# A graph kernel with groups of 17 tiles, its message halves split between ScalarE and GpSimd, and its copies, banks and turns rearranged

## The edit

A group has 17 tiles, so there are 48 groups in place of 51, and the nodes of a group's window start at `first_node(g)`. In setup ScalarE copies the products and makes their high halves, the bias is a further row of the matmul, and x's last rows are loaded ahead of the edges. In ranking VectorE makes 10 rank columns of a group and ScalarE 7, and VectorE's are made by another instruction. In the message stage ScalarE copies the turned sources first, from one bank (bank 0) instead of two, and makes the high half of each message, which GpSimd made; GpSimd makes the low half alone. The two sum matmuls of a tile are one of 128 columns, whose halves VectorE adds to z. The adjacency chunks go round three banks, and a block's overflow batch stands ahead of its last regular batch at the latest. In the layers the product leaves PSUM as two fp16 halves, and two fp16 matmuls replace each f32 one.

```diff
@@ -29,21 +29,26 @@
-G = 16
+G = 17
 NG = -(-T // G)
 TP = NG * G
 W = 96
-STEP = 62
-BEFORE = 16
+STEP = 66
+SPELL = 16
+BEFORE = 15
 SLOTS = NJ + 2
-NEXT_FROM = 58
+NEXT_FROM = 53
 SEEN = BEFORE + NP
 UP = 32.0
+def first_node(g):
+    return STEP * g - g // SPELL
+
+
 def over_blocks(g):
-    first = STEP * g // P
-    return [first, first + 1] if STEP * g % P >= NEXT_FROM else [first]
+    first = first_node(g) // P
+    return [first, first + 1] if first_node(g) % P >= NEXT_FROM else [first]
 OVER = [[g for g in range(NG) if a in over_blocks(g)] for a in range(NJ)]
@@ -60,10 +65,10 @@
     out = []
     over = [(g, NG + k, False) for k, g in enumerate(OVER[a])]
     for g0 in range(0, NG, BT):
-        out.append([(g, g, True) for g in range(g0, min(NG, g0 + BT))])
-        if over and over[-1][0] < g0 + BT:
+        if over and (g0 + BT >= NG or over[-1][0] < g0):
             out.append(over)
             over = []
+        out.append([(g, g, True) for g in range(g0, min(NG, g0 + BT))])
     return out
@@ -88,9 +93,9 @@
     out = []
     for c, (d0, nd) in enumerate(CHUNKS):
-        n0, n1 = max(d0, STEP * g - BEFORE, 0), min(d0 + nd, STEP * g - BEFORE + W)
+        n0, n1 = max(d0, first_node(g) - BEFORE, 0), min(d0 + nd, first_node(g) - BEFORE + W)
         if n0 < n1:
-            out.append((c, n0 - d0, n0 - STEP * g + BEFORE, n1 - n0))
+            out.append((c, n0 - d0, n0 - first_node(g) + BEFORE, n1 - n0))
     return out
@@ -121,6 +126,9 @@
 STREAMED = (NC - 1) * (NQ - len(RESIDENT))
 RING = 3
 ACC = [0, 1, 2, 0, 1, 2, 3]
+
+CHUNK_BANK = (1, 5, 6)
+LAST_AT = 2 * C
 TURN = [4, 5, 6, 4, 5, 6, 7]
 TOP_AT = (NC - 1) * NJ * 2 * CHUNK
@@ -136,7 +144,7 @@
 UNSCALE = 1.0 / (W_UP * A_HI * H_UP)
 EULER = 2.718281828459045
-BY_DVE = 8
+BY_DVE = 10
 DEEP = 3
@@ -349,10 +358,10 @@
         def _(sp):
             sp.dma_start(z_acc[:, 0:NJ - 1, :], x_d[0:N - TOP, :].rearrange("(j p) c -> p j c", p=P)).then_inc(x_loaded, 16)
+            sp.wait_ge(pads_ready, 2)
+            sp.dma_start(z_acc[0:TOP, NJ - 1, :], x_d[N - TOP:N, :]).then_inc(x_loaded, 16)
             for dram, tile in ((src_d, src_row_i), (dst_d, dst_row_i), (ew_d, w_row)):
                 sp.dma_start(tile[0:TQ], dram[0:FULL].rearrange("(a q p) -> q a p", q=TQ, p=P)).then_inc(edges_loaded, 16)
-            sp.wait_ge(pads_ready, 2)
-            sp.dma_start(z_acc[0:TOP, NJ - 1, :], x_d[N - TOP:N, :]).then_inc(x_loaded, 16)
             for n, dram in enumerate((src_d, dst_d, ew_d)):
                 sp.dma_start(tail_cols[n][0:TAIL], dram[FULL:E].rearrange("(p o) -> p o", o=1)).then_inc(tails_loaded, 16)
             sp.dma_start(w_nat[0:C, :], w_d).then_inc(w_loaded, 16)
@@ -367,7 +376,7 @@
             sp.wait_ge(pq_stored, 48)
             for g in range(NG):
                 w0 = BEFORE if g == 0 else 0
-                sp.dma_start(q_window[w0:W, g, :], q16_d[STEP * g + w0:STEP * g + W, :]).then_inc(windows_loaded, 16)
+                sp.dma_start(q_window[w0:W, g, :], q16_d[first_node(g) + w0:first_node(g) + W, :]).then_inc(windows_loaded, 16)
             for k in range(NG // 3):
@@ -436,7 +445,7 @@
             nc.gpsimd.iota(iota_sq, pattern=[[1, P]], base=0, channel_multiplier=-1).then_inc(iotas_ready, 1)
             nc.gpsimd.iota(part_i, pattern=[[1, 1]], base=0, channel_multiplier=1).then_inc(iotas_ready, 1)
             nc.gpsimd.iota(iota_fold, pattern=[[1, C]], base=0, channel_multiplier=-1).then_inc(iotas_ready, 1)
-            nc.gpsimd.iota(group_i[:, 0, :], pattern=[[STEP, NG]], base=0, channel_multiplier=0).then_inc(iotas_ready, 1)
+            nc.gpsimd.iota(group_i[:, 0, :], pattern=[[STEP * SPELL - 1, NG // SPELL], [STEP, SPELL]], base=0, channel_multiplier=0).then_inc(iotas_ready, 1)
             for g in range(NG):
@@ -569,10 +578,6 @@
             for n, (a, tiles) in enumerate(BATCHES):
                 nt = len(tiles)
                 whole_msg = msg[n % DEEP][:, 0:nt * C].rearrange("p (t c) -> p t c", c=C)
-                pool.wait_ge(msg_done, n + 1)
-                if n >= DEEP:
-                    pool.wait_ge(batch_added, n - DEEP + 1)
-                nc.gpsimd.tensor_copy(msg16[n % DEEP][:, 0:nt, 0:C], whole_msg).then_inc(msg_hi_ready, 1)
                 pool.wait_ge(msg_hi_ready, n + 1)
                 nc.gpsimd.tensor_tensor(msg16[n % DEEP][:, 0:nt, C:2 * C], whole_msg, msg16[n % DEEP][:, 0:nt, 0:C],
                                         ALU.subtract).then_inc(msg_ready, 1)
@@ -595,6 +600,20 @@
         @block.scalar
         def _(act):
+
+
+            for c in range(NC):
+                d0, nb = c * CHUNK, BLOCKS[c]
+                act.wait_ge(h0_turned, c + 1)
+                nc.scalar.activation(h0t[0:C, d0:d0 + nb * P], ps[4 + c % 2][0:C, 0:nb * P], ACT.Copy).then_inc(h0t_copied, 1)
+            for c in range(NC):
+                j0, nb = c * BPC, BLOCKS[c]
+                act.wait_ge(pq_made, c + 1)
+                nc.scalar.activation(pq[:, j0:j0 + nb, :], ps[6 + c % 2][:, 0:nb * 2 * C].rearrange("p (j c) -> p j c", c=2 * C),
+                                     ACT.Copy).then_inc(pq_copied, 1)
+            act.wait_ge(pq_copied, NC)
+            nc.scalar.activation(q16[:, :, 0:C], pq[:, :, C:2 * C], ACT.Copy, scale=UP).then_inc(pq_high, 1)
+            nc.scalar.activation(p_block[:, :, 0:C], pq[:, :, 0:C], ACT.Copy, scale=UP).then_inc(pq_high, 1)
             act.wait_ge(tables_ready, 1)
@@ -630,7 +649,7 @@
                 nd = CHUNKS[c][1]
                 at = c * 2 * CHUNK
-                bank = ps[5 + c % 2][:, 0:nd] if c < NC - 1 else ps[7][:, C:C + nd]
+                bank = ps[CHUNK_BANK[c % 3]][:, 0:nd] if c < NC - 1 else ps[7][:, LAST_AT:LAST_AT + nd]
                 if a >= 2:
                     act.wait_ge(line_stored[a % 2], 32 * (a // 2))
                 nc.scalar.activation(line16[a % 2][:, at:at + nd], bank, ACT.Copy, scale=A_HI).then_inc(chunk_hi, 1)
@@ -642,14 +661,18 @@
                         chunk_high(a, c)
                 if n < NB:
                     nt = len(BATCHES[n][1])
+                    act.wait_ge(turned_ready, n + 1)
+                    if n >= DEEP:
+                        act.wait_ge(batch_added, n - DEEP + 1)
+                    nc.scalar.activation(edge_src[n % DEEP][:, 0:nt, :], ps[0][:, 0:nt * P].rearrange("p (t b) -> p t b", b=P),
+                                         ACT.Copy).then_inc(src_out, 1)
                     act.wait_ge(pre_ready, n + 1)
                     if n >= DEEP:
                         act.wait_ge(msg_ready, n - DEEP + 1)
                     nc.scalar.activation(msg[n % DEEP][:, 0:nt * C], ps[4][:, 0:nt * C], ACT.Silu, scale=1.0 / UP).then_inc(msg_done, 1)
-                    if n >= DEEP:
-                        act.wait_ge(batch_added, n - DEEP + 1)
-                    nc.scalar.activation(edge_src[n % DEEP][:, 0:nt, :], ps[n % 2][:, 0:nt * P].rearrange("p (t b) -> p t b", b=P),
-                                         ACT.Copy).then_inc(src_out, 1)
+                    act.wait_ge(msg_done, n + 1)
+                    nc.scalar.activation(msg16[n % DEEP][:, 0:nt, 0:C], msg[n % DEEP][:, 0:nt * C].rearrange("p (t c) -> p t c", c=C),
+                                         ACT.Copy).then_inc(msg_hi_ready, 1)
                 for a, c in DONE_AT.get(n - 3, ()):
                     if c < NC - 1:
                         act.wait_ge(batch_added, n - 2)
@@ -659,6 +682,12 @@
             nc.scalar.activation(hh[0][0][:, :, 0:C], norm_c, ACT.Copy, scale=H_UP).then_inc(hi_ready, 1)
             act.wait_ge(hh_ready, NC)
             act.sem_inc(bank_free, NC)
+
+            def high_half(k, c, b):
+
+                nd = CHUNKS[c][1]
+                act.wait_ge(product_ready, k + 1)
+                nc.scalar.activation(turn_hi[b][:, 0:nd], ps[ACC[c]][:, 0:nd], ACT.Copy, scale=A_HI).then_inc(turn_hi_ready, 1)
             def new_values(i, r0, c):
@@ -669,14 +698,14 @@
                 w = BLOCKS[c] * C
                 r = ROWS[c]
-                act.wait_ge(product_ready, k + 1)
-                nc.scalar.activation(halves_sb[b][:, 0:nd], ps[ACC[c]][:, 0:nd], ACT.Copy,
-                                     scale=UNSCALE).then_inc(bank_free, 1)
-
+                if c < NC - 1:
+                    high_half(k, c, b)
                 act.wait_ge(turned, k + 1)
                 nc.scalar.activation(square[0:r, 0:w], ps[TURN[c]][0:r, 0:w], ACT.Square).then_inc(squared, 1)
                 act.wait_ge(eps_ready, k + 1)
                 nc.scalar.activation(n_tanh[b][0:r, 0:BLOCKS[c]], n_eps[b][0:r, 0:BLOCKS[c]], ACT.Tanh).then_inc(tanh_ready, 1)
+                if c == NC - 2:
+                    high_half(k + 1, NC - 1, 1 - b)
                 act.wait_ge(new_ready, k + 1)
                 nc.scalar.activation(hh[1 - r0 % 2][0][0:r, d0 // P:d0 // P + BLOCKS[c], 0:C],
@@ -746,6 +775,8 @@
             link(nc.vector.tensor_scalar(ident, iota_sq, 0.0, None, ALU.is_equal))
```

(97 more changed lines are left out.)

## The program it belongs to

```python
h = relu(layernorm(x))
e = concatenate((h[src], h[dst] - h[src]), axis=1)
m = silu(batchnorm(e @ W.T))
x = x + segment_sum(m, src, 3125)

H = relu(layernorm(x))
Z = weights[0] * H
for l in range(1, 11):
    H = segment_sum(edge_weight[:, None] * H[src], dst, 3125)
    n = norm(H, axis=1, keepdims=True)
    H = H / (n + 1e-8) * tanh(n + 1e-8)
    Z = Z + weights[l] * H
out = x + Z
```

## Where the time went without the edit

| what | us |
|---|---|
| median of 3 runs | 1801.78 (1799.32 to 1805.05) |
| profiled execution | 1802.28 |
| its span | 1800.7 |
| busy: TensorE / VectorE / ScalarE / GpSimd | 1523.3 / 1078.4 / 676.6 / 489.2 |
| x landed, by the chain of waits | 18.8 |
| first ranking operation of VectorE that the chain names | 87.2 |
| busy in 120 to 300 us (ranking): TensorE / VectorE / ScalarE | 119.7 / 180.0 / 154.1 |
| busy in 600 to 800 us (messages): TensorE / VectorE / ScalarE / GpSimd | 179.4 / 136.4 / 108.7 / 104.7 |
| busy in 1200 to 1600 us (layers): TensorE / VectorE / ScalarE | 399.8 / 168.9 / 57.4 |

### Its profile

How to read it: one execution, slowest core, us unless ns; L and a number is a source line. 1 busy time by engine, 2 the same in 40 slices (tenths; PEclk the granted TensorE clock), 3 DMA queues, 4 the chain that set the end, 5 groups by cost and what they waited for, 6 DMA issues and landing times.

```text
span 1800.7 us, 52182 instructions
## 1 busy us (share of the span) xinstructions
PE 1523.3 (85%) x20920; PEld 1085.4 (60%) x20920; DVE 1078.4 (60%) x3166; ACT 676.6 (38%) x1798; POOL 489.2 (27%) x913
## 2 busy tenths in 40 slices
PE   1376666588889889888998677999999999999996
PEld 1365555588888888888888633454554545545553
DVE  5799999566676676667766732443434434434334
ACT  0088888355555555555555400111111111111111
POOL 0055555255555555555555400000000000000000
PEclk9999999699999999999999989999999999999998
DMA  2300000454554554654644299988888888898884
GB/s 49 68 18 6 5 5 6 161 226 154 201 201 157 222 195 155 233 186 164 231 170 177 88 419 423 362 317 341 326 332 318 328 337 315 325 338 318 334 320 166
DMA packets 84884, 391.58 MB, mean 217 GB/s; under 512 B 31023, under 2 KB 34352, under 8 KB 53680
## 3 DMA queue, kind: packets, MB, share of 16 engines
q1 hardware_dynamic: 84656, 388.50, 57.4%
HBM read 344.53 MB, written 43.95 MB: 216 GB/s over the span
## 4 chain that ended last, share of the span: by engine, by line
PE 62%; DVE 16%; issue 9%; ACT 8%; DMA 4%; SPq 1%; ACTq 0%; POOL 0%; DVEq 0%; POOLq 0%
PE bank L1187 35%; PE bank L1136 4%; DVE arena L841 4%; DVE arena L900 4%; ACT arena L651 4%; ACT arena L636 3%; PE bank L1157 3%; DMA arena<-adjacency 3%; PE bank L1095 3%; PE bank L1134 3%; PE bank L1125 3%; PE bank L1096 2%; PE bank L1105 2%; PE bank L1140 2%; PE bank L1102 2%
## 5 line engine op out<-in xcount | busy, mean ns | idle before, releaser
L1187 PE MATMUL bank<-arena,hh_all 128*128 128x512 f16 (+1 forms) x3500 | 682.3, 353 | 33.1 <-ACTq L661 19.9
L1187 PEld LDWEIGHTS bank<-arena,hh_all 128*128 128x128 f16 x3500 | 308.2, 99 | 384.2 <-ACTq L661 20.2
L1136 PE MATMUL bank<-arena 128*128 128x96 f16 (+13 forms) x3190 | 266.8, 200 | 0.0
L982 DVE TENSOR_REDUCE n_sq<-square 128x4 f32<-128x256 f32 (+1 forms) x70 | 27.3, 390 | 393.1 <-ACT square L677 392.3
L648 ACT ACTIVATE arena<-bank 128x256 f32<-128x256 f32 (+1 forms) x350 | 132.1, 378 | 327.1 <-PE bank L1105 327.1
L936 DVE TENSOR_TENSOR arena<-bank,arena 128x384 f32<-128x384 f32 (+1 forms) x350 | 188.9, 540 | 96.8 <-PE bank L1096 96.2
L1125 PE MATMUL bank<-arena 128*128 128x64 f16 x2708 | 244.1, 192 | 0.4 <-POOL arena L577 0.3
L577 POOL TENSOR_TENSOR arena<-arena 128x256 f16<-128x256 f32 (+1 forms) x350 | 221.6, 633 | 27.9
L575 POOL CAST arena<-arena 128x256 f16<-128x256 f32 (+1 forms) x350 | 137.7, 393 | 317.6 <-ACT arena L648 312.3
L914 DVE TENSOR_SCALAR arena<-arena 128x1024 f16<-128x1024 f16 (+1 forms) x350 | 212.5, 607 | 10.9 <-DMA arena<-slot_rows 10.9
L1136 PEld LDWEIGHTS bank<-arena 128*128 128x128 f16 x3190 | 202.8, 97 | 18.0 <-issue 0.3
(11 more groups left out here) (174 smaller groups left out, 2451.1 us busy)
## 6 DMA issues: line engine op xcount, KB each, us to landing
arena<-adjacency SPq DMA_DIRECT2D x192, 1280.0 KB, 7.2
arena<-slot_rows SPq DMA_DIRECT2D x38, 1728.0 KB, 9.8
adjacency<-arena SPq DMA_DIRECT2D x25, 1536.0 KB, 5.9
arena<-slot_rows SPq DMA_DIRECT2D x10, 1760.0 KB, 11.8
arena<-slot_rows SPq DMA_DIRECT2D x2, 1696.0 KB, 9.2
slot_rows<-arena SPq DMA_DIRECT2D x79, 0.5 KB
arena<-q_halves SPq DMA_DIRECT2D x50, 24.0 KB, 1.8
p_rows<-hh_all SPq DMA_DIRECT2D x1, 800.0 KB, 5.3
```

The costliest lines, as they stand in the source:

```text
L1136: last = nc.tensor.matmul(bank, edges, edge_dst[n % DEEP][:, u, w0:w0 + wide, 1 - h], start=False, stop=False)
L1187: last = nc.tensor.matmul(ps[ACC[c]][:, 0:nd], hh[r0 % 2][part][:, j, :], a[:, part, :], start=(j == 0 and part == 0), stop=(j == NJ - 1 a ...
```

## Forecast, written ahead of the run

VectorE was taken to bound ranking, TensorE messages (ScalarE nearly the limit) and layers. Savings of 20 us in setup, 25 in ranking, 90 in messages and 30 in layers sum to 165, giving 1640 us, range 1590 to 1700.

## On the chip

The edit saved 5.4% of the run time.

The changed kernel takes 1705.7 us (1703.08 to 1706.03, 4 runs) against 1802.12 us of the kernel before, measured beside it: the ratio is 0.9462, with a 95% interval of 0.9444 to 0.9479. It is faster by 96 us, where 162 had been forecast; 1705.7 lies just above the range.

A forecast was written before the change was run, and what follows sets the result against it.

The forecast's parts named there:

- The main cause of the measured gain: Message stage: TensorE sets the pace; fewer tiles, a merged sum and a third bank bring it to 592 us, 90 saved.
- One 128-column sum instead of two of 64: Message stage: one 128-wide sum matmul for two 64-wide ones saves some 0.045 us a tile, 57 us.
- the three savings of the forecast: Message stage on TensorE: about 1276 tiles (682 to 643 us), the merged sum (57 us), the third bank (about 25 us).
- the 31 us: Message stage: saving held back because ScalarE, at 552 us with the cast, becomes nearly the limit; stage put at 592 us.
- the 25 us granted to them: Message stage: a third chunk bank takes off part of TensorE's waits for a freed bank, about 25 us.
- the step that failed: Ranking, bound by VectorE: ten new columns take 2.3 us instead of 2.9, 48 groups replace 51; 25 us saved.
- The 0.23 us: Ranking: estimated VectorE time of a 128-element scalar_tensor_tensor rank column, from 0.42 us for 256 elements.
- Setup: Setup: copies and bias adds leave VectorE for ScalarE, layernorm no longer waits for x's tail; 20 us saved.
- Layers: Layers, TensorE fully busy: two fp16 matmuls take about half of the f32 turns, 3.5 us in each of nine layers, 30 us.

## Looking back

### Why the prediction was right on three stages and wrong on ranking

**The main cause of the measured gain: right.** The message stage shrank from 687.6 to 588.0 us, and with it the kernel from about 1802 to 1705.7. It was forecast that TensorE sets the pace there and that fewer tiles and a third bank for the adjacency chunks help. TensorE is busy for 565.50 of the 588.0 us. The 80 tiles that are gone (1274 instead of 1354) are some 41 us at the old pace of 687.6 / 1354 = 0.508 us. With two chunk banks in place of three the kernel took 1737.86 us, so that bank is 32 us of the gain. The remaining 27 us were not isolated. The traces point to shorter waits: TensorE waited 49.4 us of the stage for a freed bank before the change and only 18.2 us in the changed kernel with two banks.

**Inside that stage two terms were mis-sized, and the total came out near in part by luck.** One 128-column sum instead of two of 64 was to save 0.045 us a tile, 57 us. In 200 us of the stage TensorE's busy time of a tile fell only from 179.42 / 397 = 0.452 to 190.80 / 432 = 0.442 us, so all changes to its work together gave at most 0.010 us a tile, 13 us. With two banks even that is gone: its busy time of a tile over the stage is 579.64 / 1274 = 0.455 us, and it was 615.91 / 1354 = 0.455 us before the change. Against this, the three savings of the forecast made 121 us, and 31 of them were taken back because ScalarE, with the cast added, was to be nearly the limit at 552 us. It was busy for 482.83 us of 588.0, and with the cast put back on GpSimd alone the ratio to the kernel before stayed at 0.946: the 31 us had no ground. They and the waits, which fell by more than the 25 us granted to them, made up for the sum that saved almost nothing.

**Ranking: the step that failed.** The prediction said that a rank column takes 0.36 us in the old form and about 0.23 us in the new one, so that ten new ones are cheaper than eight old ones, and ranking saves 25 us. It took 54.0 us more, 305.2 instead of 251.2 us. The step that failed is the comparison of these two prices. The 0.36 us was a mean of two kinds of record: most columns take 0.243 us, and one of each group is held (up to 1.576 us) while GpSimd's 1.53 us product runs. The 0.23 us stood for a new column without any hold, but the new form takes 0.339 us and is held in the same way, up to 1.740 us. Like for like, from one start to the next, a free column costs 0.16 us in the old form and 0.26 us in the new one, so the new form is dearer and not cheaper; with its hold it came to 0.43 us of VectorE's time on average. With GpSimd's product cut from 1.617 to 0.899 us the longest column fell from 1.740 to 1.020 us, which shows whose hold it is.

So each of the two choices lost. With the old form of the column alone the kernel took 1658.23 us, with eight columns alone 1679.84 us, and with both put back 1644.5 us, inside the range that was forecast. VectorE bounds the stage (in 120 to 300 us it is busy for 180.0 us in both kernels) while ScalarE waits: giving VectorE two more columns moved work to the engine that ends last. The 17-tile groups are not the cause: with the columns as before, in groups of 17, ranking took 243.6 us. Nor is TensorE's lower clock, a mean of 0.86 of full speed in ranking where it was 0.95: TensorE does not end last there, and with GpSimd's product halved the clock was 0.84 and ranking still took only 269.6 us.

The Trainium skill, on its page SBUF — State Buffer, section "Who interferes with whom", says that a VectorE instruction with two inputs in SBUF contends with a GpSimd instruction that reads SBUF, that one in a two-port mode (which a tensor_scalar can enter) contends with GpSimd too, and that the one that issues second blocks until the first is done. The trace agrees in the hold of both forms: 1.576 us at longest for the tensor_scalar beside a 1.53 us product, 1.740 us for the two-input form beside one of 1.617 us. Whether the old form runs in a two-port mode, no run here shows.

The size 0.23 us came from halving a 0.42 us record of 256 elements. A free record of 128 took 0.339 us, so halving the elements did not halve it. That row had no scalar read per partition, and the column has one; the rows also differ in their types, and which of these counts was not tried.

**Setup: right, undersized.** Taking copies and bias adds off VectorE and loading x's tail first was forecast at 20 us; ranking began at 59.4 instead of 87.2 us, 27.8 us sooner. x landed at 6.8 instead of 18.8 us, 12 us sooner. The two parts were not tried apart.

**Layers: the work was right, new waits were put at nothing.** The fp16 turns were to take half of the f32 ones, 30 us in all; the stage lost 22.9 us. TensorE's busy time from the first layer's first matmul to the end fell from 727.65 to 693.05 us, by 34.6 us, a little more than forecast. Its idle time rose by 11.7 us, from 28.5 to 40.2 us: it waits 10.5 us for VectorE's low half of a product, where it waited 4.4 us for ScalarE's copy, and 17.0 us for the adjacency's loads instead of 13.1 us. What these waits cost was not tried.

### What to carry to other kernels

Before a mean duration goes into a sum, look at the shortest, median and longest record of that line: a few held records make a cheap instruction look dear, and another form that meets the same hold gains nothing. Work split between two engines goes to the one that waits, here ScalarE, which had 24.7 us of idle time in ranking before the change and 73.2 us after it. And a third buffer where a producer waits for a slower eviction can be worth more than a leaner instruction: here 32 us, against at most 13 us from all changes to TensorE's own work on a tile.

### What the runs showed of the hardware that was not expected

A rank column of VectorE that starts just after GpSimd's long product takes until about the end of that product, whether it is a tensor_scalar with one tensor input (1.576 us, median 0.243) or a scalar_tensor_tensor with two (1.740 us, median 0.339). The wait is paid once per GpSimd instruction and not per VectorE instruction: of the columns behind it one in a group still takes some 0.4 us (0.43 us in the changed kernel, beside a short GpSimd product of 0.39 us), and the rest take about their median. Cutting the product by 0.72 us cut the longest column by 0.72 us.

Two 64-column matmuls into one PSUM region cost TensorE hardly more than one of 128 columns with the same weights: 0.090 us busy each before (71.7 us / 795) and 0.171 us after (74.0 us / 434), 0.010 us a tile, at a granted clock of 1.00 in both stretches.
